# Mixture 1: the experts' weight loads issued by ACT's queue at the start of an expert's blocks

## The edit

The weight loads of expert q+2, with the wait for `w2l` ahead of them, leave SP's program and enter ACT's, between `first_high(q + 1)` and the loop over the expert's blocks. The data, the buffers and the condition for the loads stay.

```diff
@@ SP
                     with sp.Fori(0, n_blocks) as i:
                         into(xr0[bass.ds((q - 1) * REGION + i * BLK, BLK), :], first + i)
-                    if not isinstance(q, int) or q + 2 <= M0.E:
-
-                        sp.wait_ge(r0["w2l"], q)
-                        load_expert0(sp, q + 2, par)
                 experts(sp, M0, expert)
@@ ACT
                     if not last:
                         first_high(q + 1, 1 - par, n)
+                    if not isinstance(q, int) or q + 2 <= m.E:
+
+                        act.wait_ge(r0["w2l"], q)
+                        load_expert0(act, q + 2, par)
                     with act.Fori(lo, hi) as r:
                         chunks(r, q)
```

## The program it belongs to

```python
def _L0_ffn_ref(x, router_W, router_b, sW1, sb1, sW2, sb2, eW1, eb1, eW2, eb2):
    xt = x.reshape(n, d)                                    # 2048 x 256
    shared = jax.nn.relu(xt @ sW1 + sb1) @ sW2 + sb2
    probs = jax.nn.softmax(xt @ router_W + router_b, axis=-1)
    top_p, top_i = jax.lax.top_k(probs, 3)                  # 3 of 15 experts for a token
    cw = cw.at[jnp.arange(n)[:, None], top_i].set(top_p)
    h = jax.nn.relu(jnp.einsum('nd,edh->neh', xt, eW1) + eb1)
    ye = jnp.einsum('neh,ehd->ned', h, eW2) + eb2           # eW1, eW2: 15 x 256 x 256
    routed = jnp.einsum('ned,ne->nd', ye, cw)
    return (shared + routed).reshape(b, l, d)
```

## Where the time went without the edit

| | before |
|---|---|
| median of 3 executions | 896.8 us |
| the profiled execution's own time | 895.41 us |
| its span in the profile | 893.5 us |
| busy share PE / DVE / ACT / POOL | 78% / 56% / 46% / 40% |
| granted TensorE clock, mean | 0.91 |
| share of DMA in the chain that ended last | 10%, of it `XG<-xr` 6% |
| experts of this mixture, in the span | about 210 to 406 us |

### Its profile

The page is one execution under the profiler, slowest core; times in us unless marked ns, Lnnn a source line. Parts: engine busy times, 40 slices in busy tenths (PEclk is TensorE's granted clock), DMA queues, the critical chain, the costliest instruction groups (busy, mean ns, idle before and its releaser), DMA issues.

```text
span 893.5 us, 16831 instructions
## 1 busy us (share of the span) xinstructions
PE 697.2 (78%) x4743; PEld 643.1 (72%) x4744; DVE 498.7 (56%) x1397; ACT 408.7 (46%) x948; POOL 361.1 (40%) x438
## 2 busy tenths in 40 slices
PE   5988786792466778663557689989899999979995
PEld 4777665682466767562446578989899999979995
DVE  2777886610344556442688874445257655664653
ACT  2434332230343544432243344546476766754762
POOL 1333536773233545433133360066125433452333
PEclk9999996696788999988678898989999999989998
DMA  7500001285332545345223102135255262563432
GB/s 210 176 13 24 12 12 38 94 304 189 96 120 90 161 123 155 115 138 197 64 82 95 60 30 84 48 135 187 87 136 138 47 148 38 147 178 94 99 52 23
DMA packets 66429, 94.72 MB, mean 106 GB/s; under 512 B 6885, under 2 KB 56793, under 8 KB 66137
## 3 DMA queue, kind: packets, MB, share of 16 engines
q1 hardware_dynamic: 46905, 49.32, 18.4%
q0 software_dynamic: 17312, 42.87, 17.2%
q10 hardware_dynamic: 2176, 2.10, 0.7%
HBM read 60.73 MB, written 33.54 MB: 106 GB/s over the span
## 4 chain that ended last, share of the span: by engine, by line
PE 43%; DVE 13%; DMA 10%; POOL 7%; issue 7%; ACT 3%; SPq 2%; DVEq 1%; POOLq 0%; ACTq 0%
PE YY L923 17%; PE bank L913 14%; DMA XG<-xr 6%; POOL xr L542 5%; PE YY L857 4%; PE bank L676 3%; PE bank L849 2%; DVE X L1702 2%; DMA yt<-Y,IDX 1%; POOL rstd L508 1%; DVE st L1334 1%; DMA W1S<-in_L_ffn_ew 1%; SPq L314 1%; DMA G<-yt 1%; ACT hF L1169 1%
## 5 line engine op out<-in xcount | busy, mean ns | idle before, releaser
L498 POOL TENSOR_TENSOR rest<-mhalf 128x1 f32<-128x1 f32 x127 | 50.2, 396 | 248.2 <-DVE Y L1787 121.2
L1216 ACT ACTIVATE hH<-bank,BCOL 128x256 fp32r<-128x256 f32 x216 | 109.2, 505 | 82.4 <-PE bank L913 60.6
L1720 DVE TENSOR_TENSOR hL<-hF,hH 128x256 fp32r<-128x256 f32 x216 | 89.5, 429 | 67.2 <-ACT hF L1216 65.5
L1216 ACT ACTIVATE hF<-bank,BCOL 128x256 f32<-128x256 f32 x216 | 110.3, 511 | 0.0
L542 POOL DMA_INDIRECT xr<-XNR,POSI x80 | 80.8, 1010 | 31.7 <-issue 23.4
L508 POOL TENSOR_TENSOR rstd<-ve,mhalf 128x2 f32<-128x2 f32 x48 | 34.6, 725 | 138.4 <-DVE ve L1345 83.0
L913 PE MATMUL bank<-xgH,even_w1h 128*128 128x256 f32 x288 | 81.9, 292 | 7.9 <-ACT hF L1216 7.6
L676 PE MATMUL bank<-ident,XG 128*128 128x128 f32 x212 | 36.8, 301 | 64.9 <-DMA XG<-xr 64.9
L913 PE MATMUL bank<-xgH,even_w1l 128*128 128x256 f32 x288 | 80.6, 288 | 0.0
L923 PE MATMUL YY<-even_w2h,hH 128*128 128x256 f32 x288 | 77.7, 294 | 0.0
L676 PEld LDWEIGHTS bank<-ident,XG 128*128 128x128 f32 x212 | 25.9, 152 | 70.0 <-DMA XG<-xr 70.0
(11 more groups left out here) (256 smaller groups left out, 1991.6 us busy)
## 6 DMA issues: line engine op xcount, KB each, us to landing
XG<-xr SPq DMA_DIRECT2D x53, 272.0 KB, 2.9
W1S<-in_L_ffn_ew POOLq DMA_DIRECT2D x8, 1024.0 KB, 9.2
W2S<-in_L_ffn_ew POOLq DMA_DIRECT2D x8, 1024.0 KB, 6.6
xr<-PAD SPq DMA_DIRECT2D x23, 272.0 KB, 4.4
G<-yt SPq DMA_DIRECT2D x24, 256.0 KB, 3.7
CTXS<-in_ctx SPq DMA_DIRECT2D x16, 256.0 KB, 2.7
W1S<-in_L_ffn_eW SPq DMA_DIRECT2D x15, 256.0 KB, 3.0
W2S<-in_L_ffn_eW SPq DMA_DIRECT2D x15, 256.0 KB, 3.4
```

The costliest lines, as they stand in the source:

```text
L498: return pool.tensor_tensor(rest[:, cell:cell + 1], mhalf[:, 0:1], mhalf[:, 0:1], ALU.add)
L1216: return act.activation(dst, pH[hc % m.hidden][:, 0:BLK], ACT.Relu, bias=cols(L + "sb1", q * m.HC + hc))
L1720: dve.tensor_tensor(hL[:, hc, :], hF[:, hc % m.hidden, :], hH[:, hc, :].bitcast(F32), ALU.subtract).then_inc(f["hL"], 1)
```

## Expected

Blocks were taken as bound by a ring of row load, PE's transposes, ACT, DVE and next row load; 33 - 10 - 2 + 4 = 25 us off 896.8 gave 871.8 us, with 860 to 885 us in 8 cases of 10.

## On the chip

Run time went down by 2.9%.

The changed kernel takes 868.91 us (median of 4 executions, 868.09 to 871.62) against 896.41 us for the kernel before, measured beside it on the same chip: ratio 0.9705, 95% interval 0.9666 to 0.9744. The profiled execution took 868.92 us, its span is 867.0 us.

A forecast was written before the change was run, and what follows sets the result against it.

The forecast's parts named there:

- 33 us of row waits: PE's row waits in the expert stage: about 33 of 64.9 us come from expert changes and can go.
- 64.9 us of row waits: PE's idle time over the whole expert stage until a row load has landed, the start of the sum.
- 1.0 us of ordinary wait for each of 32 row loads: PE's usual wait for rows at each block: 32 of the 64.9 us, taken to stay.
- 10 us for thirteen waits and issues: ACT, ahead of the first ReLU: waiting for DVE's split and issuing two loads costs 0.6 to 0.9 us each time.
- 2 us for late weights: ACT's next split, at experts of one block: weight loads may land late, charged 2 us.
- 4 us to a faster clock: PE's slow matmuls at expert changes: they should speed up as PE idles less, credited 4 us.
- The way to a slower kernel: SP's rows at changes: DVE copy holds them, 33 us stay, ACT pays 0.9 us thirteen times; about 908 us; slower 0.04.

## Looking back

### Why the prediction was right in its time, and where its sum was not

The prediction said 871.8 us, with 25 us off; 868.9 us was measured. The main cause of the gain is the one it named: SP works in order, and after an expert of a single block its next row load stood behind a wait for DVE's split of the second weights, two issues and two table reads. Taking these from SP one after the other gave a staircase: 896.5 us before; 890.7 us with the table reads ahead of the wait; 882.8 us with the weight issues moved to ACT too; 868.9 us with the wait gone from SP as well. In this order the steps are 5.7, 8.0 and 13.9 us, so the wait itself is half of the 27.6 us; another order was not run and could share them out otherwise. All four compute everything; in the middle two SP's loop over the experts was also written anew.

In what follows a change is the step from one expert to the next, and the 32 blocks are the stretch between DVE's additions for the first and the last of them, 185.0 us before and 158.5 us after.

**It took 33 us of row waits to go.** Over the 32 blocks PE's wait for rows fell from 49.4 to 16.4 us, 33.0 us. The size is right, its derivation was not. It took 64.9 us of row waits, of which 15.5 us lie ahead of the 32 blocks, in the wait for the stage's first rows, which the change can't touch; and it left 1.0 us of ordinary wait for each of 32 row loads, 32 us, where 16.4 us stayed. The two errors cancelled, which is luck. It also spread the gain over all changes. It lay with six experts: 2, 3, 5, 6, 11 and 13, with one block, took 10.8 to 11.6 us each and now take 5.5 to 7.0 us, because behind their rows SP came to a wait for a split that was not yet made, while the first blocks of the other experts lost 5.8 us together.

**It charged ACT 10 us for thirteen waits and issues, and 2 us for late weights.** This step failed. With the loads and ACT's wait for them left out, the same 32 blocks took 155.6 instead of 158.5 us: about 2.9 us, from one profile of each. At the two changes that were read, ACT's second issue ended at 256.19 and 261.90 us and its first ReLU had its input only at 256.50 and 262.57 us.

**It left out what takes the place of a wait that goes.** PE reads two table entries at a change. Before, at the change from expert 6 to 7, this lay hidden: PE had just waited 6.13 us for rows, all inputs of its next 12 matmuls were ready, its sequencer read the tables at 278.1 and 278.9 us while these matmuls ran until 280.6, and PE went from one expert's last matmul to the next one's first without idle time. After, at the same change, the reads start when the last matmul ends: "issue" idle time rose from 7.7 to 17.8 us over the 32 blocks, 1.66 us at this change. Reading the two entries twice made the kernel 21.6 us slower (890.5 us), which shows that these reads are on the path: each extra pair added 1.2 us of idle time, and PE's matmuls took 9.7 us more at a lower granted clock (0.91 instead of 0.99). The Trainium skill, in "Advanced Engine Details and Errata" (Sequencer Loop), says that the sequencer pushes engine instructions into a queue, in which they wait for their semaphores, and executes control instructions itself. The trace before agrees: its table reads run beside queued matmuls; the trace after shows 1.66 us of idle time at the same reads when none is left.

**It credited 4 us to a faster clock.** PE was busy 7.4 us less for the same 868 matmuls, at a granted clock of 0.99 instead of 0.91. Before, the clock stood at its lower level (granted 0.50, 1.2 GHz) after the 6.13 us of idle time, with matmuls of 0.41 us, against 1.00 and 0.28 us in the blocks of expert 7 that follow. The two stretches of the kernel before (stretch, its length, busy us and instructions of PE, PEld, DVE, ACT and POOL, granted clock, DMA share, GB/s):

```profile
277.00:282.90 5.90, 5.90 (x28) 5.90 (x29) 2.24 (x5) 1.72 (x3) 0.86 (x2) 0.50 0.18 47
283.90:297.00 13.10, 10.36 (x81) 9.55 (x81) 7.22 (x19) 6.36 (x16) 6.67 (x11) 1.00 0.43 124
```

In sum: 33.0 and 7.4 us gained, 10.1 us given to PE's table reads and 3.9 us to longer waits for ACT's ReLU (1.7 us of these go when the weight loads are left out), 26.4 us of the 26.5 us that the stage and the span lost. The forecast came close by luck: 12 us charged to ACT and the late weights, of which about 2.9 us were there, stood in for the 10.1 us that were missed on PE.

**The way to a slower kernel** was that SP's rows were held by a DVE copy instead, and that the 33 us would stay. They went. In the kernel before, the rows behind the split were asked for at 274.21 us, 8.1 us after DVE's copy had ended (266.14):

```profile
265.96 0.18 DVE L1647 COPY META<-XG 128x32 f32 x1 [3.05 <-DMA XG<-xr]
```

In the kernel after it is the copy that holds them, but only by 0.28 us, and they go out 1.9 us before the split ends.

### What to carry to other kernels

A queue's program order is a dependency: look for the load that is urgent behind a wait that is not, and price the wait apart from the issues, as it can be the larger part (13.9 of 27.6 us here, taken away last). When a wait is taken away, ask what was hidden in it, above all register reads at loop borders, which no busy column shows and which stood here as "issue". And look at the distribution: the average expert has two blocks, but the gain lay in those with one.

### What the runs showed of the hardware

Two table reads into PE's registers add 1.2 us of idle time a pair when nothing is queued behind them (16.6 us over 14 added pairs), and more by the clock: the kernel lost 21.6 us for 15 pairs. In the trace a read is one load instruction of 0.30 us and register instructions behind it, and the second load starts 0.75 us after the first. The Trainium skill, in "DMA: Bandwidth & Descriptors" (Latency and other measured facts), gives `tensor_load` a floor of about 600 ns. The trace differs: PE's TENSOR_LOAD instructions took 0.29 to 0.30 us as a rule (294 ns the shortest, 304 ns the median over the stage), and the measurement decides.

At the six changes behind an expert of one block, a 272 KB row load took 2.7 to 3.3 us from issue to PE's use when issued 2.0 to 2.8 us behind the second weight load, 3.4 to 4.2 us when issued 0.9 us behind it in the same queue, and 3.3 to 3.7 us when issued within 0.6 us of both weight loads, which ACT issued. So a second queue did not bring the landing back to what it was. POOL's transfers run at the same time, and how much of the longer landing is theirs is not shown. The Trainium skill, on the same page (Issuing engines are not separate DMA queues), says that transfers of different engines run on the same 16 DMA engines and interleave, and that a second issuing engine saves only the time to initiate them, which is usually small beside the transfer. The landings agree. The saving was not small here: moving the issues to ACT took 8.0 us off the kernel, as on SP they stood in the ring.

Leaving loads out can change how much work is done: with the weights of two experts used for all, the second mixture ran one block more and took 11.3 us longer, so that the kernel was 9 us slower although the stage under test was 2.9 us shorter. Only the time of the 32 blocks, not that of the kernel, could be used.
